# Layer-norm prologue of a four-layer fused kernel: sums kept in PSUM, the scaling by 1/std done as a matmul, and loads put in another order

### Which function is being tuned?

```python
x = x + _L0(x, subject)        # x @ W[subject].T + b[subject]
x = x + _L1(x, language)       # h = relu(x @ w1 + b1); s = x + h @ w2 + b2
                               # layernorm(s) * gamma + beta
x = x + _L2(x, expert)         # gelu(x @ fc1.T + b) @ [fc2; expert rows].T + b
x = x + _L3(x, subject)        # relu(x @ wi'.T) @ wo'.T, wi' and wo' = plain + ALPHA * lora (common and expert)
return x
```

### What does the change do?

For tile 0, l0 stays in PSUM (area 3, the tensor acc) and l1b is accumulated onto it, so that s is never formed by VectorE; the statistics and the centring read PSUM. ScalarE makes diag(1/std) from the identity. x1 in features is formed a second time by TensorE (x1_feat) in the area of ln_out, and ln_out adds (centred rows) x diag onto it, in place of x2_tok and of the turn. Res of tile 0 (x2) is written by VectorE, in step 0. fc2_0 is prepared in step 0, its low part by VectorE and not by GpSimd, and most dummy matmuls go. b1, b2 and beta are loaded by GpSimd's queue, w1 and fc1_0 by SyncE's. The rows of the expert of batch row 1 are loaded ahead of its 24 lora pieces. Some weight preparations move by a step. The last "down" keeps its four token blocks in three parts, the fourth in pairs, each summed and stored by itself.

```diff
@@ -36,14 +36,14 @@
 WARM_UP = 7
-KEEP_WARM = 10, 1, 7
+KEEP_WARM = 1
 RANK2 = 32
...
 LAG = 2
-WI_WO_AT = (8, "wi_0"), (11, "wo_0"), (14, "wi_1"), (16, "wo_1")
+WI_WO_AT = (8, "wi_0"), (11, "wo_0"), (13, "wi_1"), (15, "wo_1")
@@ -51,10 +51,10 @@
     plan = [("x_in", 0), ("w_diag", 0), ("x_in_lo", 0), ("w_fold", 0), ("w_plain", w0_), ("w_fold_lo", 0),
-            ("w_hi", w0_), ("w_lo", w0_), ("b0", 0), ("l1a", 0), ("w_adapt", 0), ("b_fold", 0), ("h1", 0),
-            ("h1_lo", 0), ("l0", 0), ("x1_copy", 0), ("l1b", 0), ("s", 0), ("bias", 0), ("w_plain", fc1_0), ("w_hi", fc1_0),
-            ("x_in", 1), ("w_plain", fc2_0), ("stats", 0), ("w_hi", fc2_0), ("centre", 0), ("x2_tok", 0), ("w_lo", fc1_0),
-            ("w_lo", fc2_0), ("ln_out", 0), ("x2_hi", 0), ("x2_lo", 0), ("x2", 0), ("x_in_lo", 1)]
+            ("w_hi", w0_), ("w_lo", w0_), ("l1a", 0), ("b0", 0), ("w_adapt", 0), ("b_fold", 0), ("h1", 0),
+            ("h1_lo", 0), ("l0", 0), ("l1b", 0), ("bias", 0), ("w_plain", fc1_0), ("w_hi", fc1_0), ("x1_feat", 0),
+            ("stats", 0), ("centre", 0), ("diag", 0), ("ln_out", 0), ("w_lo", fc1_0), ("x2_hi", 0), ("x_in", 1),
+            ("x2_lo", 0), ("x_in_lo", 1)]
     extra = {}
@@ -71,7 +71,9 @@
-    for at, piece in ((0, fc2_1), (1, fc1_1)):
+    for at, piece in ((0, fc2_0), (1, fc2_1), (2, fc1_1)):
+        if at == 0:
+            put(at, "x2", 0)
         for name in ("w_plain", "w_hi", "w_lo"):
@@ -84,9 +86,9 @@
         put(at, name, 1)
-    for at, piece in ((12, "wi_0"), (14, "wo_0"), (16, "wi_1"), (18, "wo_1")):
+    for at, piece in ((12, "wi_0"), (14, "wo_0"), (15, "wi_1"), (17, "wo_1")):
         put_lora_sum(at, 0, piece)
-    for at, piece in ((9, "w0"), (22, "fc2_1")):
+    for at, piece in ((9, "w0"), (23, "fc2_1")):
         put(at, "blocks_turn", (1, piece))
@@ -130,12 +132,12 @@
-BY_POOL = [(0, "fc2_0")]
+BY_POOL = []
...
 PROLOGUE_AREA = {("x_in", 0): 0, ("w_fold", 0): 2, ("w_plain", (0, "w0")): 3, ("w_plain", (0, "fc1_0")): 0, ("b0", 0): 1,
-                 ("l1a", 0): 2, ("b_fold", 0): 1, ("l0", 0): 3, ("l1b", 0): 1, ("bias", 0): 2, ("x_in", 1): 3,
-                 ("w_plain", (0, "fc2_0")): 2, ("ln_out", 0): 1}
+                 ("l1a", 0): 2, ("b_fold", 0): 1, ("l0", 0): 3, ("l1b", 0): 3, ("bias", 0): 2, ("ln_out", 0): 1,
+                 ("x_in", 1): 3}
@@ -147,7 +149,11 @@
         at = PLAN.index(stage)
-        if name == "w_plain":
+        if stage == ("l0", 0):
+            free = at
+        elif stage == ("l1b", 0):
+            free = PLAN.index(("centre", 0))
+        elif name == "w_plain":
             free = PLAN.index(("w_hi" if arg in BY_POOL else "w_lo", arg))
...
@@ -420,6 +428,18 @@
+        LAST_PARTS = slice(0, 2), slice(2, 3), slice(3, 4)
+        def last_sums(i, n=1):
+            if i < 3:
+                return acc[:].rearrange("p a n -> p (a n)")[:, i * D:(i + n) * D]
+            return pairs[:, 0, 0:D]
+        def s_of(t, i):
+            return x_tok[:, t % 2, i, :] if t else pair(("l1b", 0))[:, i * D:(i + 1) * D]
@@ -461,9 +481,12 @@
             elif name == "l0":
-                pe.wait_ge(x1_copied, 2 * (arg + 1))
+                if arg:
+                    pe.wait_ge(x1_copied, 2 * arg)
+            elif stage == ("l1b", 0):
+                pe.wait_ge(centred, BLK)
             elif name == "l1b":
-                pe.wait_ge(s_full, 2 * (arg + 1))
+                pe.wait_ge(s_full, 2 * arg)
             elif name == "ln_out":
@@ -490,11 +513,11 @@
             q.dma_start(b0_raw[K:K + 1, b, :].rearrange("r (h a) -> r h a", h=2),
-                        b1[bass.ds(lang, 1)].unsqueeze(1).to_broadcast([1, 2, A])).then_inc(b0_loaded[b], 16)
+                        b1[bass.ds(lang, 1)].unsqueeze(1).to_broadcast([1, 2, A])).then_inc(b1_loaded[b], 16)
...
-            q.dma_start(row_raw[A:2 * A:BLOCK, 1, :], b2[bass.ds(lang, 1)].to_broadcast([2, D])).then_inc(rows_loaded[b], 16)
+            q.dma_start(row_raw[A:2 * A:BLOCK, 1, :], b2[bass.ds(lang, 1)].to_broadcast([2, D])).then_inc(b2_loaded[b], 16)
@@ -626,17 +649,16 @@
             load_piece(PIECE_NO[(0, "w0")])
+            sp.wait_ge(lang_loaded, 16)
+            lang = [sp.value_load(idx[0:1, B:B + 1], min_val=0, max_val=w1.shape[0] - 1)]
+            w1_loads(sp, lang[0], 0)
             sp.wait_ge(rows_zero, 1)
             b0_loads(sp, subj[0], 0)
-            sp.wait_ge(lang_loaded, 16)
-            lang = [sp.value_load(idx[0:1, B:B + 1], min_val=0, max_val=w1.shape[0] - 1)]
-            b1_load(sp, lang[0], 0)
             adapt_loads(sp, lang[0], 0)
-            b2_loads(sp, lang[0], 0)
+            load_piece(PIECE_NO[(0, "fc1_0")])
             load_x(1)
+            gamma_loads(sp, lang[0], 0)
             load_piece(PIECE_NO[(0, "fc2_0")])
-            gamma_loads(sp, lang[0], 0)
-            beta_loads(sp, lang[0], 0)
             load_piece(PIECE_NO[(0, "fc1_1")])
@@ -670,11 +692,12 @@
                     load_expert_blocks(1)
+                    load_lora(1)
                 elif name == "ln_out" and arg + 2 < TILES:
...
-                    sp.wait_ge(x2_tok_full, BLK * (arg + 1))
+                    sp.wait_ge(x2_tok_full, BLK * arg)
                     for a in range(QUARTERS):
...
@@ -695,12 +716,10 @@
                         continue
-                    for half in range(2):
-                        pair_of = slice(half * BLK // 2, (half + 1) * BLK // 2)
-                        sp.wait_ge(out_copied, half + 1)
-                        sp.dma_start(rows.rearrange("(i p) d -> p i d", p=P)[:, pair_of, :],
-                                     out_tok[:, pair_of, :]).then_inc(out_stored, 16)
-            sp.wait_ge(out_stored, OUT_STORES * (TILES - 1) + 16 * 2)
+                    for n, of in enumerate(LAST_PARTS):
+                        sp.wait_ge(out_copied, n + 1)
+                        sp.dma_start(rows.rearrange("(i p) d -> p i d", p=P)[:, of, :], out_tok[:, of, :]).then_inc(out_stored, 16)
+            sp.wait_ge(out_stored, OUT_STORES * (TILES - 1) + 16 * len(LAST_PARTS))
@@ -734,7 +753,8 @@
                 if name == "b0":
-                    pe.wait_ge(b0_loaded[arg], 16 * 2)
+                    pe.wait_ge(b0_loaded[arg], 16)
+                    pe.wait_ge(b1_loaded[arg], 16)
                     turn(dst[:, 0:K + 1], b0_raw[:, arg, :]).then_inc(pair_full, 1)
@@ -753,7 +773,7 @@
                     if arg == 0:
-                        for n in range(KEEP_WARM[1]):
+                        for n in range(KEEP_WARM):
                             keep_busy(dst)
@@ -818,7 +838,7 @@
                             last = mm(dst[:, i * D:(i + 1) * D], x_block_lo, w0_hi[:, k], start=False,
-                                      stop=i % 2 == 1 and k == K - 1)
+                                      stop=arg > 0 and i % 2 == 1 and k == K - 1)
                         if i == BLK // 2 - 1:
@@ -828,19 +848,36 @@
                     for i in range(BLK):
-                        mm(dst[:, i * D:(i + 1) * D], h1_hi[:, i * P:(i + 1) * P], w2_both[:], start=i % 2 == 0, stop=False)
+                        mm(dst[:, i * D:(i + 1) * D], h1_hi[:, i * P:(i + 1) * P], w2_both[:],
+                           start=arg > 0 and i % 2 == 0, stop=False)
                         last = mm(dst[:, i * D:(i + 1) * D], h1_lo[:, i * P:(i + 1) * P], w2_bias[:], start=False,
...
                     last.then_inc(pair_full, 1)
+                elif name == "x1_feat":
+                    drained(pe, ("ln_out", 0))
+                    dst = pair(("ln_out", 0))
+                    for c in range(K):
+                        of = slice(c * P, (c + 1) * P)
+                        for k in range(K):
+                            exact(dst[:, c * TOKENS:(c + 1) * TOKENS], w0_hi[:, k, of], w0_lo[:, k, of],
+                                  res_hi[:, 0, k], res_lo[:, 0, k], k == 0, False)
+                elif stage == ("ln_out", 0):
+                    for k in range(K):
+                        for i in range(BLK):
+                            pe.wait_ge(centred, i + 1)
+                            pe.wait_ge(diag_ready, i + 1)
+                            last = mm(dst[:, k * TOKENS + i * P:k * TOKENS + (i + 1) * P], x_tok[:, 0, i, k * P:(k + 1) * P],
+                                      rstd_diag[:, i], start=False, stop=i == BLK - 1)
+                        if k == 0:
+                            last.then_inc(half_full, 1)
+                    last.then_inc(pair_full, 1)
                 elif name == "ln_out":
-                    if arg == 0:
-
-                        for n in range(KEEP_WARM[0]):
-                            keep_busy(dst)
                     for i in range(BLK):
-                        pe.wait_ge(x2_tok_full, BLK * arg + i + 1)
+                        pe.wait_ge(x2_tok_full, BLK * (arg - 1) + i + 1)
                         for k in range(K):
@@ -855,8 +892,6 @@
                         wait_released(pe, LAST_EARLY[2])
```

(81 more changed lines are left out.)

### Where does the old version spend its time?

One profiled execution on the slowest core, in us unless ns is written; L12 is line 12 of the kernel. 1 busy time (PEld: TensorE's weight loads), 2 busy tenths in 40 slices (PEclk: granted clock), 3 DMA queues, 4 the chain that ended last, 5 costly groups with the idle time before them and its releaser, 6 DMA issues.

```text
span 234.5 us, 3383 instructions
## 1 busy us (share of the span) xinstructions
PE 226.8 (97%) x1146; PEld 189.8 (81%) x1146; DVE 139.4 (59%) x228; ACT 111.0 (47%) x178; POOL 34.4 (15%) x30
## 2 busy tenths in 40 slices
PE   7799999999999999999999999999999999999994
PEld 7799798887888898686898888888888888889993
DVE  1449679688758829947966756272734493226222
ACT  2467864695547743345772634245455452222220
POOL 4124102103004440500000100000023422000000
PEclk9999999999999999999999999999999999999999
DMA  4796574346357552110050013100230002303202
GB/s 139 197 292 109 77 108 107 69 66 101 61 88 120 88 75 37 16 17 1 7 85 0 1 27 49 18 0 0 37 55 0 0 0 36 50 6 60 32 0 89
DMA packets 73747, 13.61 MB, mean 58 GB/s; under 512 B 69355, under 2 KB 73283, under 8 KB 73731
## 3 DMA queue, kind: packets, MB, share of 16 engines
q1 hardware_dynamic: 72002, 12.22, 29.3%
q10 hardware_dynamic: 1600, 1.18, 1.8%
q0 software_dynamic: 128, 0.01, 0.0%
HBM read 10.24 MB, written 2.10 MB: 53 GB/s over the span
## 4 chain that ended last, share of the span: by engine, by line
PE 75%; SPq 15%; issue 3%; DMA 3%; DVE 2%; ACT 1%; DVEq 0%
PE hid_ps L712 11%; PE hid_ps L714 11%; PE hid_ps L713 11%; PE acc L712 9%; PE acc L713 9%; PE acc L714 9%; SPq L608 5%; SPq L556 3%; SPq L536 2%; DMA b_raw<-in_L_cond_b_dram 2%; PE acc L906 2%; PE pairs L717 2%; PE acc L905 2%; PE acc L904 2%; SPq L532 1%
## 5 line engine op out<-in xcount | busy, mean ns | idle before, releaser
L1087 ACT ACTIVATE hid_hi<-hid_ps 128x512 fp32r<-128x512 f32 x32 | 19.1, 596 | 57.0 <-PE hid_ps L714 57.0
L1255 DVE SCALAR_TENSOR_TENSOR hid_lo<-hid_ps,hid_hi 128x512 fp32r<-128x512 f32 x32 | 21.9, 684 | 29.8 <-ACT hid_hi L1087 29.8
L1082 ACT ACTIVATE hid_hi<-hid_ps,bias 128x512 fp32r<-128x512 f32 x32 | 22.0, 688 | 35.4 <-PE hid_ps L714 35.0
L1101 DVE TENSOR_TENSOR hid_lo<-hid,hid_hi 128x512 fp32r<-128x512 f32 x32 | 22.6, 707 | 15.3 <-ACT hid L1085 15.1
L712 PE MATMUL hid_ps<-res_hi,fc_hi 128*128 128x512 f32 x64 | 25.6, 400 | 0.5 <-DVE res_lo L1219 0.4
L712 PE MATMUL hid_ps<-res_hi,wi_hi 128*128 128x512 f32 x64 | 25.5, 398 | 0.5 <-DVE hid_lo L1255 0.5
L712 PE MATMUL acc<-hid_hi,fc_hi 128*128 128x512 f32 x64 | 25.6, 400 | 0.0
L713 PE MATMUL hid_ps<-res_lo,wi_hi 128*128 128x512 f32 x64 | 25.4, 396 | 0.0
L714 PE MATMUL hid_ps<-res_hi,fc_lo 128*128 128x512 f32 x64 | 25.4, 396 | 0.0
L713 PE MATMUL acc<-hid_lo,fc_hi 128*128 128x512 f32 x64 | 25.3, 396 | 0.0
L714 PE MATMUL acc<-hid_hi,fc_lo 128*128 128x512 f32 x64 | 25.3, 396 | 0.0
(11 more groups left out here) (163 smaller groups left out, 441.4 us busy)
## 6 DMA issues: line engine op xcount, KB each, us to landing
out_dram<-out_tok SPq DMA_DIRECT2D x24, 64.0 KB, 2.0
raw<-in_L_cond_fc_w_dram SPq DMA_DIRECT2D x2, 512.0 KB, 5.8
raw<-in_L_cond_wi_dram SPq DMA_DIRECT2D x16, 64.0 KB, 2.3
raw<-in_L_cond_wo_dram SPq DMA_DIRECT2D x32, 32.0 KB, 1.9
x_tok<-in_x_dram SPq DMA_DIRECT2D x16, 64.0 KB, 2.3
x_tok<-x_tok SPq DMA_DIRECT2D x32, 32.0 KB, 2.0
x_tok<-in_x_dram ACTq DMA_DIRECT2D x1, 512.0 KB, 3.5
raw<-in_L_cond_weight_dram SPq DMA_DIRECT2D x2, 256.0 KB, 3.5
```

The costliest lines, as they stand in the source:

```text
L1082: fn(dst, hid_ps[:, arg % 2], ACT.Gelu, bias=bias_fc1(j)).then_inc(hid_hi_s, 1)
L1087: fn(dst, hid_ps[:, arg % 2], ACT.Relu).then_inc(hid_hi_s, 1)
L1101: return v.tensor_tensor(lo, whole, hi.bitcast(F32), ALU.subtract)
L1255: v.scalar_tensor_tensor(out=hid_lo[:, s], in0=hid_ps[:, arg % 2], scalar=0.0, in1=hid_hi[:, s].bitcast(F32), op0=ALU.max, op1=ALU.subtrac ...
```

### How fast was the old version?

| | |
|---|---|
| median of 3 runs | 235.93 us (235.71 to 237.09) |
| profiled execution | 236.16 us, its span 234.5 us |
| TensorE busy | 226.8 us (97%) |
| VectorE, ScalarE, GpSimd busy | 139.4, 111.0, 34.4 us |
| granted TensorE clock | 1.00 throughout |
| SyncE's queue at L608 (expert rows), share of the chain that ended last | 5.1% |
| matmuls of 512 columns | in a row they start 0.24 us apart (10.80, 11.04) |

### What happened to the run time?

New time over old: 1.0064, so slower.

The changed kernel takes 237.4 us (median of 16 runs, 236.12 to 239.17), the kernel before 235.88 us (median of 16 runs): a ratio of 1.0064, 95% interval 1.0044 to 1.0083. It is slower by 0.6%, where a gain of 3.3 us was forecast. The profiled execution took 238.33 us, with a span of 236.6 us.

What follows compares the result with a forecast made beforehand. TensorE was taken to bound the kernel, busy 226.8 of 234.5 us. Start 2.3, middle 1.0 and end 0.4 less a 0.4 charge gave 3.3 us saved: 232.6 us, range 231.0 to 234.8.

Steps and rivals of the forecast that it cites:

- the term for the prologue: Start of the kernel: a shorter dependent chain lets the first layer-2 matmul start 2.3 us earlier, shortening the span nearly one for one.
- the 0.9 us: Start, TensorE: of 1.20 us standing for the b1 row, about 0.9 us goes with l1a first and b1 on another queue.
- The new matmuls: Start, TensorE: x1_feat's 12 matmuls take 2.9 us; the product with the diagonal takes 1.8 us in place of 0.9.
- Loading the expert rows of batch row 1 earlier: Middle: rows issued ahead of the 24 lora loads land over 10 us earlier, worth 1.0 us.
- The wait of 0.51 us at 98 us: Middle, TensorE at 98.23 us: taken as a wait like the 0.84 us one behind the late expert rows.
- The shorter last sum and store: End: last VectorE sum covers 256 columns, not 512, and its store is half as large, saving 0.4 us of 4 us.
- A cost of 0.4 us: VectorE: x2 of tile 0 and fc2_0's low part arrive when hid_lo 0 and the PSUM drains queue, costing 0.4 us.
- The strongest way to a slower kernel: Start: fc1_0 lands after 16 us and VectorE's added 2.5 us delay the first down matmuls, costing 3 us more: 238.5 us.

### Why was the prediction wrong?

The main cause: the change moves two weight preparations (the lora sums of wi_1 and wo_1) one step earlier, and that puts two GpSimd subtractions of 128 x 1024 elements end to end, from 78.0 to 83.6 us, on top of VectorE subtractions whose two inputs both lie in SBUF. VectorE is held until each GpSimd instruction ends: 3.46 us for a pair that takes 1.28, then 2.86 us for one that takes 0.68. TensorE stands 1.75 us for the result. In the profiled execution its granted clock then falls to 0.58 and 0.56 for two windows of 2 us, by estimate another 1.7 us; 7 of the 16 runs have the lower mean clock that goes with this, and they are among the eight slowest. The lead of 0.61 us over the kernel before at 75 us has become a lag of 3.16 us at 92 us. With only these steps put back the changed kernel took 235.15 us in place of 237.4; with only these steps moved, the kernel before took 238.32 us in place of 236.12; and with the order kept and GpSimd's two instructions taken away, the changed kernel took 234.61 us. With dummy matmuls in the place where TensorE stands, the clock stayed up in all of 12 runs and the kernel took 236.96 us.

The Trainium skill has this on the page "SBUF — State Buffer", section "Who interferes with whom": a VectorE instruction with two SBUF inputs contends with a GpSimd instruction that reads SBUF, and whoever comes second waits for the whole of the other. The traces agree: the held instructions have both inputs in SBUF; each ends 0.5 us after GpSimd's, somewhat less than its own length of 0.64 to 0.69 us; in the kernel before, the sum "merged", with one input from PSUM, took its usual 1.23 us at 79.43 us, in the midst of GpSimd's split from 78.63 to 81.04 us; and GpSimd's splits, too, took 2.82 and 2.84 us in place of 2.40, as each found a VectorE subtraction under way.

Point by point:

- The move of the lora sums had no term at all in the forecast's sum, and no reason was given for putting it at nothing. This is the step that failed first: it cost 2.2 us by either experiment, and turned a gain of 1.0 us into a loss of 1.5. It isn't the whole miss: without this move the kernel took 235.15 us, still above the forecast range of 231.0 to 234.8, and what was missing there is mostly the term for the prologue, below. The trace before already held the sign. VectorE's small instruction var_eps took 1.84 us there, beside a GpSimd split, where it takes 0.17 us by itself.

The row of the kernel before, in the timeline of VectorE:

```profile
95.74 1.84 DVE L1186 TENSOR_SCALAR var_eps<-mv 128x4 f32<-128x4 f32 x1
```

- The first layer-2 matmul was to start 2.3 us earlier, and the span to shorten nearly one for one with it. The mechanism was right, s and x2_tok left the chain, but the size was off, twice. It starts 1.63 us earlier (22.35 in place of 23.98). Of the 0.9 us that l1a (the first adapter matmul) ahead of the b1 row was to bring, 0.17 us came: l1a starts at 9.12 in place of 10.01 us, but the turn of that row (10.69 us) and a wait of 0.35 us for ScalarE's bias made from it now stand behind l1a, and l1b starts at 14.66, before at 14.83. The new matmuls took what was forecast: x1_feat 2.9 us, from 16.70 to 19.58, and the product with the diagonal 1.8 us, to 21.36. And the lead isn't all gain: the eight turns of fc2_0, done before the first layer-2 matmul until now, come after it (23.89 us). By step 3, at 37 us, the lead is 0.61 us. Work moved over the line at which the start was read was counted as work saved. Both leads vary between executions: in the profiles of the five kernels with the new prologue they are 1.40 to 2.16 us and 0.37 to 1.14 us, and the other two profiles with the old prologue differ from the kernel before by up to 0.27 us.

- Loading the expert rows of batch row 1 earlier was to bring 1.0 us. The load order alone gave 0.66 us (235.43 in place of 236.09). It ended the wait of 0.84 us near 108 us, as said; 0.84 us is how long TensorE's weight load stood there, the matmul behind it stood only 0.44 us. The wait of 0.51 us at 98 us was put down to the same cause, and that was wrong: with the rows first it stayed at 0.5 us, behind the var_eps that GpSimd's split of wo_1 held. In the changed kernel it did go, since var_eps, at 98.25 us, there comes after that split (94.94 to 97.34) and takes 0.17 us: the moved sums gave this back. With them in their old steps var_eps took 1.86 us and the wait of 0.5 us returned.

- The shorter last sum and store were to bring 0.4 us. Nothing came: with two halves in place of three parts the kernel took 235.07 us and with three 235.15. The last sum is shorter (0.41 us), but three issues take SyncE 1.40 us in place of 1.04.

- A cost of 0.4 us was charged for x2 and the low part of fc2_0 on VectorE. No such wait appeared: near 28 us TensorE stands 0.38 us for a fc_lo, as before.

- The strongest way to a slower kernel was to be a late fc1_0, for 238.5 us. It wasn't late (its turns ran at 15.85 us, before at 16.01). The kernel did become slower, but another way, and by 1.5 us and not by 2.6. That sum was off, too: 3 us lost in the prologue and the forecast's 1.0 and 0.4 us gained later make 237.5 us, not 238.5.

What the change was worth without the collision was near 1.0 us, under a third of the 3.3 us forecast: 0.6 from the prologue, 0.66 from the load order, nothing from the end, less some 0.3 us that no run here assigns. In the profiles of the changed kernel, and of it with the sums put back, the time from the last matmul's start to the end is 4.2 us where the kernel before has 3.8, with two stores as with three; that is about this size, but its cause is open.

### What carries over to other kernels?

Before an instruction list is reordered, lay GpSimd's long instructions over VectorE's and look for instructions of VectorE that take a multiple of their usual time: an instruction that takes 1.84 us once and 0.17 us elsewhere names a price that any shift by a step can raise. A start that comes earlier is a gain only as far as the same work lies before it. And where TensorE must stand, the wait can cost about twice its length when the clock falls behind it. Filling it with dummy matmuls brought 0.44 us here, removing it about 2.2, so remove it if you can.

### What did the runs show of the hardware?

VectorE and GpSimd hold each other for whole instructions when VectorE reads two SBUF inputs: 0.68 us became 2.86, and GpSimd's 2.40 became 2.82. It also befell a one-input VectorE instruction of four columns (0.17 became 1.84 us). The Trainium skill, on the page "SBUF — State Buffer" in the section "Who interferes with whom", has this too: it names tensor_scalar, which var_eps is, among the instructions that can take the shared ports in one of their faster modes.

An idle time of 1.75 us on TensorE was followed by the half-speed level in some executions and not in others: of the changed kernel's 16 runs, 7 have a mean granted clock of 0.991 or 0.992 and take 237.96 to 239.17 us, 8 have 0.997 or more and take 236.12 to 236.84 us, and one took 238.01 us at 1.000. With the sums moved alone, 4 of 5 runs had the lower clock. With dummy matmuls in the gap, none of 12 had. The Trainium skill's page "TensorE: Matmul & The Clock Gate", section "What's actually happening", says that the gate is set by how busy TensorE was recently; the runs agree.
